# The second layer's expert stage in two waves of tokens, two experts in a tile

## What was changed

The second layer's slots are divided in two waves: tokens of groups 0 and 1, then those of groups 2 and 3, each with 64 slots an expert (2 x 32 x 64, as many slots in all as before). A tile of 128 slots holds two experts, so a wave is 16 tiles (8 turns of two tiles). For a tile the transposed slots are written into two buffers of 128 columns each, one with the second 64 columns zero, one with the first 64 zero; each is multiplied by its own expert's weights into the same accumulator, so that the four matmuls of a tile become eight. GpSimd zeroes the columns once. The first wave's scatter is waited for by its own semaphore, the second's by another; GpSimd takes the first wave's rows, into a buffer of their own, when that wave's results are sent. Further, group 1 of the second layer is transposed and gets its logits between the two halves of the last group's projections (before: after the output projection of group 2); the exponentials and weights of the second layer are made for all groups at once, ahead of the experts; and the orders on all engines are changed to fit. The first layer is as before.

```diff
+    WAVES = 2
+    PW = P // WAVES
...
+    xs_half = xs_dram.rearrange("(v p) d -> p v d", p=PW)
...
     # choose
+                size = P if L == 0 else PW
+                first = 0 if L == 0 else g // WAVE_GROUPS * E * PW
+                dve.tensor_scalar(limit[:, tiles(g)], best[:, :], -float(size), float((E + 1) * size + first), ALU.mult,
...
     # product
+                    pe.wait_ge(zeroed, 2)
+                    for s in range(2):
+                        for h in range(2):
+                            for k in range(KC):
+                                at = ((s * KC + k) * 2 + h) * P
+                                for n, part in enumerate((halves(xa_hi), halves(xa_lo))):
+                                    ins = pe.matmul(O[b][:, s * D:(s + 1) * D], part[:, b, at:at + P],
+                                                    w_exp[:, (2 * (2 * q + s) + h) % E, k, :],
...
     # sync
-            sp.wait_ge(scattered, 2 * 16 * TILES)
+            scattered_wave(sp, 0)
             for c in range(SLOTS):
                 load_rows(1, c)
...
+                    if L == 1 and c == 1:
+                        scattered_wave(sp, 1)
+                        load_rows(L, WAVE_CHUNKS)
+                        load_rows(L, WAVE_CHUNKS + 1)
+                    if L == 1 and 1 < c < WAVE_CHUNKS:
+                        load_rows(L, WAVE_CHUNKS + c)
...
     # gpsimd
-            for i in range(GROUPS + 3):
+            for i in range(GROUPS + 1):
                 if i + 2 < GROUPS:
                     inv_std("A", i + 2, QA + i + 2)
                 if i == 3:
                     scatter(1, 0)
                 if 0 <= i - 1 < GROUPS:
                     inv_std("F", GROUPS + i - 1, GROUPS + i - 1)
-                if i > 3:
-                    scatter(1, i - 3)
+                if i == 3:
+                    scatter(1, 1)
+                    pool.wait_ge(pq_ready, KC * GROUPS)
+                    for part in (xa_hi, xa_lo):
+                        pool.tensor_scalar(zeros_between(part), ones_f[:, :].unsqueeze(1).to_broadcast([P, 4 * KC, P]), 0.0,
+                                           None, ALU.mult).then_inc(zeroed, 1)
+            scatter(1, 2)
+            scatter(1, 3)
+            pool.wait_ge(ld_done, KC * GROUPS)
+            all_sent(0)
+            take(1, 0, WAVE_TILES)
             all_sent(1)
             rounds(1)
-            take(0, TILES)
+            take(1, WAVE_TILES, TILES)
...
     # vector
+            number(1, 1)
+            add_mem_and_norm(3)
+            choose(1, 2)
+            norm_bias("F", GROUPS + 3, GROUPS + 3)
+            number(1, 2)
+            choose(1, 3)
+            number(1, 3)
+            top_weights(1)
             too_many(1)
             set_flag(1)
             experts(1)
...
     # tensor, within the loop over i
                 if i == 3:
                     ranks_before(1, 0)
                     ranks(1, 0)
+                    transpose_ffn(1, 1)
+                    logits(1)
+                project(i, 1)
...
     # tensor, behind the loop
+            ranks_before(1, 1)
+            ranks(1, 1)
+            out_project(3)
+            transpose_ffn(1, 2)
+            logits(2)
+            ranks_before(1, 2)
+            ranks(1, 2)
+            transpose_ffn(1, 3)
+            logits(3)
+            ranks_before(1, 3)
+            ranks(1, 3)
             counts(1)
             pe.wait_ge(x2_done, 2 * GROUPS)
             experts(1)
```

More of the change, by code:

```diff
@@ L44, in macaron_block @@
     SLOTS = TILES // CHUNK
+    WAVES = 2
+    PW = P // WAVES
+    WAVE_GROUPS = GROUPS // WAVES
+    WAVE_TILES = TILES // WAVES
+    WAVE_UNITS = PAIRS // WAVES
+    WAVE_CHUNKS = CHUNKS // WAVES
     RING = TILES // 2
@@ L99, in macaron_block, with halves, zeros_between, own_halves @@
         lgT = work[0:E, :, 0, :]
+        def halves(tile):
+            return tile[:, :, :, :].rearrange("p b k t -> p b (k t)")
+        def zeros_between(tile):
+            return tile[:, :, :, :].rearrange("p b k t -> p (b k t)").rearrange("p (m c) -> p m c", c=2 * P)[:, :, PW:PW + P]
+        def own_halves(tile, b):
+            both = tile[:, b].rearrange("p k t -> p (k t)").rearrange("p (m h c) -> p m h c", h=2 * WAVES, c=PW)
+            return both[:, :, 0::2 * WAVES - 1, :]
+        yt = [ring, work[:, :, :, :].rearrange("p a k t -> p (a k t)").rearrange("p (t d) -> p t d", d=D)]
         w_raw = work[:, 0:2].rearrange("p a k t -> p (a k t)").rearrange("p (w k d) -> p w k d", w=4, k=KC)
@@ L104, in macaron_block @@
         xs_lo = sb("xs_lo", [P, 2, 2 * KC * P], F32R)
[L105 to L108, removed]
+        one = load[:, :, :, :].rearrange("p b k t -> p (b k t)")
+        xs_one = one[:, 0:KC * P].rearrange("p (k c) -> p k c", k=KC)
+        w_one = one[:, KC * P:KC * (P + D)].rearrange("p (k o) -> p k o", k=KC)
+        mask_one = one[:, KC * (P + D):KC * (P + 2 * D)].rearrange("p (k o) -> p k o", k=KC)
+        x_one, y_one = (one[:, KC * (P + 2 * D) + i * D:KC * (P + 2 * D) + (i + 1) * D] for i in range(2))
         w_nat = sb("w_nat", [P, KC, D])
@@ L121, in macaron_block @@
         iota_e = sb("iota_e", [P, E], I32)
-        expert = sb("expert", [P, E], BF16)
+        expert = sb("expert", [P, 1 + WAVES, E], BF16)
         prefer = sb("prefer", [P, E])
@@ L183, in macaron_block @@
         slot_done, limit_done, late_done, row_done = sems("slot_done", "limit_done", "late_done", "row_done")
-        scattered, cn_ready, most_done, over_done = sems("scattered", "cn_ready", "most_done", "over_done")
+        scattered, scattered_b, zeroed, cn_ready, most_done, over_done = sems("scattered", "scattered_b", "zeroed", "cn_ready", "most_done", "over_done")
         lowmax_done, low_ready, low_f_done, flag_done = sems("lowmax_done", "low_ready", "low_f_done", "flag_done")
@@ L204, in macaron_block @@
         XT_ATT, XT_FFN = [XT_EXP[0] + PAIRS], [[], []]
[L205 to L211, removed]
+        for g in range(1, GROUPS):
+            XT_ATT.append(len(uses))
+            uses = uses + A
+        for g in range(GROUPS):
+            XT_FFN[1].append(len(uses))
+            uses = uses + F
         XT_EXP[1] = len(uses)
@@ L228, in sent, with y_slot, scattered_wave @@
             return 16 * ((CHUNKS // SLOTS + (i == SLOTS - 1)) * L + n)
+        def y_slot(L, c):
+            return c % SLOTS if L == 0 else WAVES * (c // WAVE_CHUNKS) + c % WAVES
+        def scattered_wave(eng, wave):
+            if wave == 0:
+                eng.wait_ge(scattered, 16 * (TILES + WAVE_TILES))
+            else:
+                eng.wait_ge(scattered_b, 16 * WAVE_TILES)
         def rounds_needed(eng, L):
@@ L253, in send_results @@
             def send_results(L, c):
-                i = c % SLOTS
+                i = y_slot(L, c)
                 parts = 2 if c == CHUNKS - 1 else 1
@@ L263, in experts @@
                 for c in range(CHUNKS):
-                    if c + SLOTS < CHUNKS:
+                    if L == 0 and c + SLOTS < CHUNKS:
                         load_rows(L, c + SLOTS)
                     send_results(L, c)
+                    if L == 1 and c == 1:
[4 more added lines that the diff above has]
+                        load_rows(L, WAVE_CHUNKS + c)
             def rounds(L):
@@ L276, in rounds @@
                             sp.wait_ge(v["tile_free"], n + 1)
-                            sp.dma_start(x_one.unsqueeze(1), xs_tiles[:, bass.ds(e, 1), :]).then_inc(v["rows"], 16)
+                            if L == 0:
+                                sp.dma_start(x_one.unsqueeze(1), xs_tiles[:, bass.ds(e, 1), :]).then_inc(v["rows"], 16)
+                            else:
+                                for w in range(WAVES):
+                                    sp.dma_start(x_one[w * PW:(w + 1) * PW].unsqueeze(1), xs_half[:, bass.ds(e + w * E, 1), :]
+                                                 ).then_inc(v["rows"], 16)
                             sp.dma_start(mask_one.unsqueeze(1), masks_T[:, bass.ds(e, 1)]).then_inc(v["mask"], 16)
                             sp.wait_ge(v["yout"], n + 1)
-                            sp.dma_start(ys_tiles[:, bass.ds(e, 1), :], y_one.unsqueeze(1)).then_inc(v["back"], 16)
+                            if L == 0:
+                                sp.dma_start(ys_tiles[:, bass.ds(e, 1), :], y_one.unsqueeze(1)).then_inc(v["back"], 16)
+                            else:
+                                for w in range(WAVES):
+                                    sp.dma_start(ys_half[:, bass.ds(e + w * E, 1), :], y_one[w * PW:(w + 1) * PW].unsqueeze(1)
+                                                 ).then_inc(v["back"], 16)
                     sp.wait_ge(v["tile_free"], ROUNDS * E + 1)
@@ L346, in scatter, with take, all_sent @@
                 for t in range(g * J, (g + 1) * J):
-                    scatter_tile(t, scattered)
-            def take(first, end):
```

(174 more changed lines are left out.)

36 lines of the change are left out of this document (18 added, 18 removed).

## What the kernel has to compute

```python
def ffn(x):                                   # 32 experts, top 1
    logits = x @ router_w.T                   # (tokens, 32)
    top1_w = max(softmax(logits)); top1_idx = argmax(logits)
    w_q = clip(round(weight / 0.5), -1, 1) * scale[:, None]
    # token t: (w_q * expert_masks[top1_idx[t]]) @ x[t] * top1_w[t]

def memory(x):                                # along each sequence of 256
    store = (x @ Wv) * sigmoid(x @ Wg + bg) * sqrt(0.05)
    mem[s] = 0.95 * mem[s - 1] + store[s]
    return (mem * sigmoid(x @ Wq + bq) * sqrt(0.05)) @ Wo

x = x + 0.5 * ffn(layernorm(x))
x = x + memory(layernorm(x))
x = x + 0.5 * ffn(layernorm(x))
```

## Where the time went without the edit

| what | before |
|---|---|
| median time | 248.54 us |
| profiled execution, time | 248.21 us |
| profiled execution, span of the profile | 246.4 us |
| TensorE matmul busy | 149.3 us (61%) |
| VectorE busy | 160.2 us (65%) |
| ScalarE busy | 88.7 us (36%) |
| GpSimd busy | 77.8 us (32%) |
| chain that ended last | PE 44%, issue 19%, POOL 11%, DMA 11%, DVE 10% |

### Profiler output for the unedited kernel

One profiled execution on the slowest core, in us unless ns is written; L12 is line 12 of the kernel. 1 busy time (PEld: TensorE's weight loads), 2 busy tenths in 40 slices (PEclk: granted clock), 3 DMA queues, 4 the chain that ended last, 5 costly groups with the idle time before them and its releaser, 6 DMA issues.

```text
span 246.4 us, 2941 instructions
## 1 busy us (share of the span) xinstructions
PE 149.3 (61%) x910; PEld 122.4 (50%) x910; DVE 160.2 (65%) x419; ACT 88.7 (36%) x150; POOL 77.8 (32%) x85
## 2 busy tenths in 40 slices
PE   3995400189679000899999999969305999900000
PEld 3542400189568000588888878858205999800000
DVE  6748898648998527499978787782502688713332
ACT  2874496425725002385537143344001233200000
POOL 1314777000000068880110106237630000017770
PEclk9999555559999655599999999995555799975555
DMA  6999997699964322320000001003229499524674
GB/s 190 329 427 346 418 428 297 214 394 395 382 230 164 124 65 85 100 82 9 3 1 0 0 3 64 23 1 110 85 79 355 131 299 295 175 94 142 191 215 135
DMA packets 26753, 43.62 MB, mean 177 GB/s; under 512 B 2288, under 2 KB 22896, under 8 KB 25072
## 3 DMA queue, kind: packets, MB, share of 16 engines
q1 hardware_dynamic: 23664, 35.04, 39.9%
q0 software_dynamic: 3072, 8.39, 10.9%
HBM read 24.55 MB, written 18.87 MB: 176 GB/s over the span
## 4 chain that ended last, share of the span: by engine, by line
PE 44%; issue 19%; POOL 11%; DMA 11%; DVE 10%; ACT 2%; POOLq 1%; SPq 1%; DVEq 0%; ACTq 0%
PE O L983 13%; POOL ring L338 6%; PE XT L970 6%; PE O L1043 6%; PE PV L1030 5%; PE PQ L1030 5%; PE PG L1030 5%; POOL rows_by_expert L334 4%; DMA xt<-in_x 3%; DMA ring<-results_by_expert,row 2%; DMA results_by_expert<-xf 2%; PE XT L865 2%; DVE xs_lo L679 2%; PE RT L921 2%; DMA ring<-rows_by_expert 2%
## 5 line engine op out<-in xcount | busy, mean ns | idle before, releaser
L338 POOL DMA_INDIRECT ring<-results_by_expert,row x32 | 32.3, 1010 | 92.0 <-issue 92.0
L983 PE MATMUL O<-w_exp,xs_hi 128*128 128x256 f32 x128 | 37.1, 321 | 5.7 <-DVE xs_lo L679 5.4
L970 PE MATMUL XT<-ident,ring 128*128 128x128 f32 x128 | 22.0, 305 | 28.0 <-DMA ring<-rows_by_expert 17.1
L334 POOL DMA_INDIRECT rows_by_expert<-xf,row x32 | 32.0, 1000 | 18.7 <-issue 9.4
L464 ACT CAST xs_hi<-XT 128x512 fp32r<-128x512 f32 x32 | 18.7, 586 | 48.7 <-PE XT L970 48.6
L679 DVE TENSOR_TENSOR xs_lo<-XT,xs_hi 128x512 fp32r<-128x512 f32 x32 | 22.1, 690 | 19.8 <-ACT xs_hi L464 19.1
L713 DVE SCALAR_TENSOR_TENSOR xt<-ring,half_w,xt 128x256 f32<-128x256 f32 x32 | 15.3, 483 | 29.7 <-DMA ring<-results_by_expert,row 29.7
L983 PE MATMUL O<-w_exp,xs_lo 128*128 128x256 f32 x128 | 33.6, 295 | 0.0
L983 PEld LDWEIGHTS O<-w_exp,xs_hi 128*128 128x128 f32 x128 | 26.2, 204 | 10.3 <-DVE xs_lo L679 10.0
L970 PEld LDWEIGHTS XT<-ident,ring 128*128 128x128 f32 x128 | 17.0, 159 | 28.2 <-DMA ring<-rows_by_expert 17.2
L331 POOL TENSOR_TENSOR rstd<-var_eps,neg_half 128x4 f32<-128x4 f32 x12 | 12.4, 1030 | 49.9 <-DVE var_eps L568 49.9
(11 more groups left out here) (119 smaller groups left out, 267.9 us busy)
## 6 DMA issues: line engine op xcount, KB each, us to landing
w_mask<-in_masks_T SPq DMA_DIRECT2D x8, 1024.0 KB, 23.2
ring<-rows_by_expert SPq DMA_DIRECT2D x16, 512.0 KB, 5.8
results_by_expert<-xf SPq DMA_DIRECT2D x14, 512.0 KB, 3.4
rows_by_expert<-w_mask SPq DMA_DIRECT2D x4, 1024.0 KB, 13.7
xt<-in_x SPq DMA_DIRECT2D x4, 512.0 KB, 6.3
out_x<-xt SPq DMA_DIRECT2D x8, 256.0 KB, 2.7
work<-in_att_w SPq DMA_DIRECT2D x1, 1024.0 KB, 12.7
results_by_expert<-xf SPq DMA_DIRECT2D x4, 256.0 KB, 2.2
```

What stands on the lines that cost most here:

```text
L334: pool.indirect_dma_start(xs_dram, bass.IndirectOffsetOnAxis(ap=row[:, t:t + 1], axis=0), xf[:, t, :], None, bounds_check=LAST_ROW, oob_is ...
L338: pool.indirect_dma_start(yt[:, t, :], None, ys_dram, bass.IndirectOffsetOnAxis(ap=row[:, t:t + 1], axis=0), bounds_check=LAST_ROW, oob_is ...
L970: ins = pe.transpose(XT[b][:, at:at + P], xs[:, 2 * m + s, k * P:(k + 1) * P], ident[:, :])
L983: ins = pe.matmul(O[b][:, s * D:(s + 1) * D], part[:, b, (s * KC + k) * P:(s * KC + k + 1) * P], w_exp[:, 2 * q + s, k, :], start=(k == 0 ...
```

## Expected

The prediction took the kernel's last third as serial, with TensorE setting the expert loop. Take -10.5, products +15 and idle stretch -6 gave -1.5 us: 247.0 us, between 243.5 and 251 us.

## Timing with the edit

Slower: a run takes 0.57% more time than it did.

The changed kernel took 250.24 us (median of 15 runs, 249.21 to 251.66) against 248.93 us for the kernel before (15 runs beside it, 247.98 to 249.78). The ratio is 1.0057, with a 95% interval of 1.0036 to 1.0079: slower by 0.57%.

What follows compares the result with a forecast made beforehand.

Steps and rivals of the forecast that it cites:

- The take: End of the kernel: half of GpSimd's sixteen-tile take moves under the second wave's products; 10.5 us less.
- The products: Expert loop, set by TensorE: eight matmuls a turn become sixteen, at least 0.95 us longer each turn; 15 us more.
- The idle stretch: TensorE's wait before experts: last group's scatter and load drop out, first product at 182 to 185 us; about 6 us less.
- The prediction's own way to a slower time: Turns grow by the full 1.20 us (19 us in all), idle stretch gives only 4 us: about 253 us; slower 0.34.

## Review

### Why the prediction was wrong

It forecast 247.0 us (243.5 to 251) and faster; the kernel took 250.24 us, within the range but 0.57% slower. The sum had three terms.

*The take: forecast 10.5 us less, right.* Half of the indirect DMAs that fetch the results moved under the second wave's products; from the last product to the end it was 20.8 us instead of 30.8, 10.0 us less. (Eight tiles at 1.30 us are 10.4 us, not 10.5.)

*The products: forecast 15 us more, nearly right.* From first to last product it was 40.1 us instead of 26.3, 13.8 us more. That is 0.86 us for each of the sixteen turns, where the forecast had 0.95 us at the least: sixteen matmuls took 1.91 us at the full clock, and the eight before alternated between 0.95 and 1.20 us. With the second expert's products left out, transposes and products of a turn went from 2.35 to about 1.5 us.

*The idle stretch: forecast 6 us less, and this is the step that failed.* The first product was to come at 182 to 185 us; it came at 188.1 us, 1.2 us earlier than before. The mechanism was named: GpSimd computes the last group's deviation (the inverse standard deviation of its normalisation) only behind the scatter of group 1 and the zeroing of the two slot buffers, and TensorE reaches its first expert only behind the last group's logits, ranks and counts. Its sizes were too small. The scatter was taken to begin at about 162 us and began at 164.4 us. The zeroing was estimated at 1.2 to 2.4 us a buffer, with no row for such an instruction on GpSimd, and took 2.85 and 2.74 us in the chain of waits. The deviation came at 174.8 us and not at 170 to 173, and the first product 13.3 us behind it and not 12. (The forecast's own terms, 162 us, four tiles at 1.3 us and the two buffers, add up to 169.6 to 172.0 us.)

Against the middle of the forecast the first product came 4.6 us late. The end of the scatter is 2.0 us of that (some 1.5 of them through the fall of TensorE's clock told below), the zeroing another 2.0, and the path behind the deviation 1.3, less 0.7 by which the forecast of the deviation lay above its own terms. The kernel came out 1.3 us slower by the medians, so, as an estimate from these numbers, either of the first two alone was enough to turn the sign.

The Trainium skill, in "GPSIMD Engine Reference", section "Engine selection", calls an elementwise operation of one input roughly line-rate on GpSimd. This trace does not agree: the zeroing of 1,024 columns took 2.74 to 2.85 us, 2.7 to 2.8 ns a column, where VectorE's product over as many columns took 1.2 us, and the measurement decides.

The main cause of the slower time is this: the 5.6 us of zeroing, of which the forecast had counted 2.4 to 4.8 us, stood in GpSimd's order in front of the last group's deviation, which the start of the experts waits for. With the zeroing moved into a stretch in which GpSimd had nothing to do, and nothing else changed, the first product came at 182.6 us and the kernel took 244.76 us, ratio 0.9848 to before (0.9795 to 0.9901). The idle stretch then gave 6.7 us, as much as forecast. The doubled products are the larger cost, 13.8 us, but the take pays 10.0 us of them, and the start was to pay the rest; only the start failed to.

The prediction's own way to a slower time had two halves: a turn longer by the full 1.20 us, which did not come, and a late deviation that leaves 4 us of the idle stretch, which came in a stronger form, with 1.2 us left. Not separated by a run are the other parts of the late deviation: its input was 3.5 us later than before, and group 1's scatter held it for 2.6 us. Of the 3.5 us about 1.5 are a fall of TensorE's granted clock during the last projections, which the forecast did not have; that the rest comes from group 1's logits, which now stand ahead of these projections, is argued and not shown.

### What to carry to other kernels

Setup work that no one waits for yet, such as zeroing a buffer, goes into a stretch in which its engine is idle, and never in front of a small operation that a long chain waits for: an engine's order is a queue. Where the price of an instruction on an engine has no row in the profile, take a wider bound than that of a similar operation on a faster engine, and see which term of the sum then changes its sign. When a change trades work for overlap, write what pays for the extra work as terms of their own, since one that fails turns the sum.

### What the runs showed of the hardware

While GpSimd zeroed, some VectorE operations took longer. Two rows of the changed kernel's timeline:

```profile
169.16 1.33 DVE L666 TENSOR_TENSOR hot<-cand,best 128x128 bf16<-128x128 f32 x1
...
170.41 1.70 DVE L670 TENSOR_SCALAR limit<-best 128x4 f32<-128x4 f32 x1
```

For the next group the same two took 0.29 and 0.16 us, with no zeroing beside them. The Trainium skill, in "SBUF — State Buffer", section "Who interferes with whom", has a VectorE instruction with two SBUF inputs contend with a GpSimd instruction that reads SBUF. The trace agrees: the first operation above has two inputs in SBUF, and the zeroing reads its ones from there. The same page of the Trainium skill, in section "SBUF: two separate sides", has the loser blocked for the whole instruction. On this the trace agrees only in part. The second operation above, which has one input, was held until 172.1 us, when the first zeroing ended. But with the zeroing put directly behind the last deviation, an operation with two inputs that takes 0.16 us alone took 1.04 us and ended at 171.8 us, while that zeroing ran from 170.7 to 173.5 us, and a later one with two inputs, at 172.3 us, took its usual 0.16 us.

With group 1's ranks, transposes and logits between the projections (145.3 to 149.2 us in the changed kernel), TensorE paused for 0.85 us at about 146.6 us, waiting for ScalarE's copy. In three of the five profiles with that order the granted clock then fell to half (1.2 GHz) for some 3 us, between 149 and 156 us (0.80 and 0.63 by stretches of 3 us in the changed kernel); in the profile before it was 1.00 throughout. Matmuls that are 0.63 us for a pair in the records were 1.06 us. The other two profiles had the pause without the fall, so what decides it stays open. Its price can be read on GpSimd, from group 1's deviation to group 2's: 20.6 us in the changed kernel, where the clock fell, and 19.1 us with the zeroing put behind the last deviation, where it did not and where nothing ahead of these rows was changed. Their rows, of the changed kernel first:

```profile
140.74 1.01 POOL L379 TENSOR_TENSOR rstd<-var_eps,neg_half 128x4 f32<-128x4 f32 x1 [11.72 <-DVE var_eps L645]
...
161.38 1.04 POOL L379 TENSOR_TENSOR rstd<-var_eps,neg_half 128x4 f32<-128x4 f32 x1 [7.71 <-DVE var_eps L645]
```

```profile
142.66 1.01 POOL L379 TENSOR_TENSOR rstd<-var_eps,neg_half 128x4 f32<-128x4 f32 x1 [11.73 <-DVE var_eps L646]
...
161.77 1.04 POOL L379 TENSOR_TENSOR rstd<-var_eps,neg_half 128x4 f32<-128x4 f32 x1 [6.17 <-DVE var_eps L646]
```

The other two profiles with the fall have 20.7 us, the other one without it 19.1 us.
